# Window scores of 16 tokens, probabilities spread among zeros by DMA and value rows read back from DRAM, in a fused decoder layer

## The chip, the core and the metric

One core of a Trainium2 chip. The metric is device time in microseconds of one execution of the whole program. PE is the matrix engine, DVE the vector engine, ACT the scalar engine, POOL the general one; SP does nothing but wait for semaphores and issue DMAs, one behind the other. Times inside a trace count from the start of its span.

## The reference

64 sequences of 128 tokens by 128 features go through one decoder layer; a second input gives each sequence 77 rows of 96 as context.

```python
local_out  = chunk_attention(x, chunk=16)                # 16 heads of 8 features, windows of 16 tokens
# the same attention over the tokens r, r+3, r+6, ... (r = 0, 1, 2), again in windows of 16
atrous_out = chunk_attention(x taken apart by 3, padded to 43 rows, chunk=16)
x = layernorm(x + linear(local_out + atrous_out, Wo, bo))
x = layernorm(x + cross_attention(x, ctx))               # one head, 77 keys
g = einsum('bsh,ehf->ebsf', x, w_gate)                   # 8 experts, 128 -> 512
u = einsum('bsh,ehf->ebsf', x, w_up)
h = silu(g) * u
y = einsum('ebsf,efh->ebsh', h, w_down)                  # weighted over the experts by a soft router
x = layernorm(x + y_weighted)
```

All is in 32-bit floating point.

## The kernel before

**Tiles.** A group is T = 4 sequences (512 tokens); there are 16 groups. Weights stay on the chip, each split into a high and a low part, so that a 32-bit product of the FFN is three matmuls of 128x512 (`triple`, L548 to L550). The FFN of a group has 32 chunks n (8 experts by 4 pieces of 128), and a chunk has three places: 0 is the gate triple, 1 the up triple, 2 the down triple of an earlier chunk.

**Order.** After a prologue (weights in 24 pieces, attention of group 0), a loop runs the FFN of group g - 1 with the attention of group g in between. The table `AT` gives every attention step of PE, DVE, ACT and POOL a place (n, place); `walk` runs the FFN's part of a place and then the attention steps put there. Each engine follows its own order, and semaphores tie them. Nothing is reordered at run time. SP's order was written out, not in the table. The last FFN runs alone.

**Windows.** The 8 windows of 16 tokens and the windows of the three dilated sequences are held as 9 blocks of 32 tokens (4 local ones, 5 dilated ones; the last is made of the tails of 16, 16 and 10). For scores, POOL expands the queries of a block by head (`qe`, into `Qbd`), so that 128 rows are 4 heads by 32 queries. A bank of PSUM takes four blocks: first a mask matmul, which puts -1e30 where query and key are of different windows (`mrow`, `mcol`, L393), then four 32-bit products of 128x128 (L395; two instructions each). A step `sc` is a bank, two per sequence; `sc_last` is the fifth dilated block of the four sequences.

**Softmax.** DVE takes the maximum and subtracts it (L861, L862), ACT takes exp in `S` (1152 columns per sequence, 32 keys in each row of a block, half of them masked), DVE sums and inverts (`rs`, L878, L879), POOL multiplies (`nm`, L1043), DVE transposes in blocks of 32x32 (`tr`, L887) and PE multiplies with the values (`av`, L476, 32x32 tiles; L is the local part, A the dilated part).

**Values.** `Vst` holds value rows by block and head quarter. After `vn` (PE) and the copy to `vS` (ACT, L669), SP issues 40 DMAs from `vS` to `Vst` on the chip (`spread_values`, L345 and L351).

**Semaphores that matter below:** `pair_done0/1` (a pair of PSUM banks written), `s_ready`, `p_ready`, `prec_ready`, `pn_ready` (scores, exponentials, reciprocals, probabilities ready), `pt_ready` (transposed), `vloc_in`, `vatr_in` (values landed). A step in the loop waits for counts that grow with g.

Of the kernel before, what the change touches and what calls it, by code (L numbers as in the profile page):

```python
# [69 lines left out]
def constants():  # L70
    c = np.zeros((P, C_ALL), np.float32)
    p = np.arange(P)
    c[:, C_ID:C_ID + P] = np.eye(P)
    c[:, C_HEADV:C_HEADV + HEADS] = (np.arange(HEADS)[None] % QUAD) == (p[:, None] // 32)
    c[:, C_HEADQ:C_HEADQ + QUAD] = np.arange(QUAD)[None] == (p[:, None] % 32) // HD
    half = (np.arange(P) % BLK) // CHUNK
    khalf = (np.arange(BANK) % BLK) // CHUNK
    for s in range(2):
        c[s, C_MROW:C_MROW + P] = half == s
        c[s, C_MCOL:C_MCOL + BANK] = np.where(khalf == s, 0.0, MASKED)  # L80
    return c
# [3 lines left out]
JOBS = ["xt", "qk", "vn", "sc_last"] + [f"sc{b}" for b in range(T)]  # L85
JOBS += ["av", "kv", "wo", "x1t", "qx", "sx", "pt", "ax", "x2t", "rt"]
# [4 lines left out]
LOC_DMAS = NLOC * QUAD  # L91
ATR_DMAS = (DIL + 3) * QUAD


def atrous_half(r):
# [45 lines left out]
DVE_ATT_LINKS = 26  # L141
# [3 lines left out]
def build_decoder(nc, x, ctx, cst, WqT, WkT, WvT, WoT, bq, bk, bv, bo, Wxq, Wxk, Wxv, bxq, bxk, bxv,  # L145
# [13 lines left out]
    with ExitStack() as stack:  # L159
# [27 lines left out]
        mrow = sb("mrow", [P, P], BF16)  # L187
        mcol = sb("mcol", [P, BANK], BF16)
# [24 lines left out]
        Pt = late[:, :].rearrange("p (s g j k) -> p s g j k", s=2, g=NQ, j=NBLK)  # L213
# [5 lines left out]
        Vst = sb("Vst", [P, T, NBLK, QUAD, BLK])  # L219
        Vcol = Vst[:, :, :, :, :].rearrange("p b j h (d q) -> p b j q (h d)", q=NQ)  # L220
        qo = sb("qo", [P, (2 * SBLK + T) * P])
        Qbd = qo[:, 0:2 * SBLK * P].rearrange("p (b j h k) -> p b j h k", b=2, j=SBLK, h=QUAD)
        Qbd_last = qo[:, 2 * SBLK * P:].rearrange("p (b h k) -> p b h k", b=T, h=QUAD)
        oT = qo[:, 0:TOK].rearrange("p (b t) -> p b t", b=T)
        big = sb("big", [P, T * NQ * NBLK * BLK])
        S = big[:, :].rearrange("p (b g j k) -> p b g j k", b=T, g=NQ, j=NBLK)
# [15 lines left out]
        cst_in = big[:, 0:C_ALL - C_KEEP]  # L242

        smax = sb("smax", [P, SBLK * NQ])
        prec = sb("prec", [P, 2, NQ * NBLK])
# [14 lines left out]
        params_in = sem("params_in")  # L260
# [41 lines left out]
        def tokens(view, j):  # L302

            if j < NLOC:
                return view[..., BLK * j:BLK * (j + 1)]
            v = view.rearrange("p b (i r) -> p b r i", r=DIL) if len(view.shape) == 3 else \
                view.rearrange("p (i r) -> p r i", r=DIL)
            if j < NLOC + DIL:
                return v[..., j - NLOC, 0:BLK]
            r = j - NLOC - DIL  # L310
            return v[..., r:r + 2, BLK:BLK + CHUNK]
# [5 lines left out]
        def _(sp):  # L317

            for dst, src in ((cs[:, :], cst[:, 0:C_KEEP]), (cst_in, cst[:, C_KEEP:C_ALL]),
# [6 lines left out]
            def load(g, first=False):  # L326
                if not first:
                    sp.wait_ge(pair_done[PAIR["xt"]], done_at("xt", g - 1))
                    sp.wait_ge(xb_ready, 2 * (g - 1) + 1)
# [7 lines left out]
            def spread_values(g, first=False):  # L337

                sp.wait_ge(vS_ready, g + 1)
                if not first:  # L340
                    sp.wait_ge(pair_done[PAIR["av"]], done_at("av", g - 1))
                for j in range(NLOC + DIL):
                    own = slice(BLK * j, BLK * (j + 1)) if j < NLOC else slice(j - NLOC, j - NLOC + DIL * BLK, DIL)
                    for h in range(QUAD):
                        sp.dma_start(Vst[BLK * h:BLK * (h + 1), :, j, h, :], vS[own, :, BLK * h:BLK * (h + 1)])\  # L345
                            .then_inc(vloc_in if j < NLOC else vatr_in, 16)
                for j, half, r in ((NLOC + DIL, 0, 0), (NLOC + DIL, 1, 1), (NBLK - 1, 1, 2)):
                    own = atrous_half(r)
                    for h in range(QUAD):
                        at = BLK * h + CHUNK * half  # L350
                        sp.dma_start(Vst[at:at + len(own), :, j, h, :],  # L351
                                     vS[own[0]:own[-1] + 1:DIL, :, BLK * h:BLK * (h + 1)]).then_inc(vatr_in, 16)

            sp.sem_inc(out_stored, 16)
            load(0, first=True)
            for n in range(PIECES):
                if n == 6:
                    spread_values(0, first=True)
# [774 lines left out]
```

## Time and profile before

| | us |
|---|---|
| median of 3 runs | 1778.49 (1777.84 to 1778.81) |
| profiled execution | 1777.75 |
| its span in the trace | 1775.9 |
| first FFN triple of the loop | at 109.40 |
| one trip of the loop | 105.26 (742.11 to 847.37) |
| packets of all DMAs | 105557, 26.27 MB |

The span is shorter than the execution by 1.85 us, which the trace does not cover. An engine's busy time counts its instructions; matmuls overlap their neighbours, so that a busy PE is not a PE at its peak. The granted clock (PEclk) is a share of full speed, 1.00 in the loop.

### The profile page before, as it was taken

The page shows a single profiled execution, that of the slowest core. Times are in us where ns is not written, and L with a number is a line of the kernel's source. Part 1 is how long each engine was busy: PE and PEld are TensorE (multiplying, and loading weights), DVE is VectorE, ACT ScalarE, POOL GpSimd, SP SyncE. Part 2 cuts the span into 40 slices and gives each one's busy share as a digit, 9 for nine tenths or more (in the row PEclk, how much of TensorE's full clock was granted, in tenths as well). Part 3 has the DMA queues.
Part 4 walks back from the last instruction along what each step waited for, and adds up shares of the span by engine and source line. Part 5 has one row for each costly group of instructions (what it writes and reads, how often), then busy time and mean ns, then how long its engine had stood idle before and what let it go on. Part 6 is the DMA issues. An engine that isn't in the chain of part 4 may idle for free.

```text
span 1775.9 us, 36923 instructions
## 1 busy us (share of the span) xinstructions
PE 1635.2 (92%) x12279; PEld 1314.4 (74%) x12310; DVE 1140.6 (64%) x2091; ACT 1027.2 (58%) x1716; POOL 1174.5 (66%) x892
## 2 busy tenths in 40 slices
PE   5369999999999999999999999999999999999997
PEld 4257778777777877777777777877777787777775
DVE  5247585766758666675766758576675856667643
ACT  2235656565566555656555565656556656565654
POOL 4556676666667667676766667676666766666665
PEclk9579999999999999999999999999999999999999
DMA  2310010100001000000100001010000100000000
GB/s 74 103 30 7 2 27 2 20 7 12 14 0 26 0 19 8 9 17 0 23 3 16 11 8 19 0 20 7 13 14 0 26 0 19 7 1 17 0 6 7
DMA packets 105557, 26.27 MB, mean 15 GB/s; under 512 B 81906, under 2 KB 103348, under 8 KB 105524
## 3 DMA queue, kind: packets, MB, share of 16 engines
q1 hardware_dynamic: 104288, 25.41, 6.4%
q10 hardware_dynamic: 1236, 0.44, 0.1%
q8 instruction: 19, 0.31, 0.1%
q14 instruction: 14, 0.11, 0.0%
HBM read 13.22 MB, written 4.19 MB: 10 GB/s over the span
## 4 chain that ended last, share of the span: by engine, by line
PE 61%; issue 16%; POOL 12%; ACT 5%; DVE 3%; SPq 2%; ACTq 1%; DMA 0%; POOLq 0%; DVEq 0%
PE pair L395 9%; PE ring L548 9%; POOL hL L1072 9%; PE ring L550 8%; PE ring L549 8%; PE y_ps L548 5%; PE y_ps L549 4%; PE y_ps L550 4%; PE pair L476 2%; PE ring L543 2%; PE pair L393 1%; DVE late L887 1%; ACT hH L723 1%; ACT L675 1%; SPq L345 1%
## 5 line engine op out<-in xcount | busy, mean ns | idle before, releaser
L1072 POOL TENSOR_TENSOR hL<-sh,hH 128x512 fp32r<-128x512 f32 x512 | 660.3, 1291 | 443.0 <-ACT hH L723 443.0
L758 ACT ACTIVATE sh<-ring 128x512 f32<-128x512 f32 x512 | 306.6, 599 | 450.3 <-PE ring L550 441.0
L983 DVE TENSOR_TENSOR sh<-sh,ring 128x512 f32<-128x512 f32 x512 | 347.0, 680 | 251.6 <-PE ring L550 242.3
L723 ACT CAST hH<-sh 128x512 fp32r<-128x512 f32 x512 | 313.6, 612 | 56.4 <-DVE sh L983 51.7
L548 PE MATMUL ring<-x2H,wH 128*128 128x512 f32 x512 | 219.1, 428 | 26.2 <-ACT sh L758 15.4
L548 PE MATMUL y_ps<-hH,wH 128*128 128x512 f32 x512 | 225.4, 440 | 17.9 <-POOL hL L1072 17.9
L548 PE MATMUL ring<-xsH,wH 128*128 128x512 f32 x512 | 219.4, 428 | 0.0
L395 PE MATMUL pair<-late,qo 128*128 128x128 f32 x1152 | 191.3, 312 | 17.8 <-ACT vS L669 14.8
L550 PE MATMUL y_ps<-hH,wL 128*128 128x512 f32 x512 | 201.9, 394 | 0.0
L549 PE MATMUL y_ps<-hL,wH 128*128 128x512 f32 x512 | 201.8, 394 | 0.0
L550 PE MATMUL ring<-xsH,wL 128*128 128x512 f32 x512 | 201.6, 394 | 0.0
L549 PE MATMUL ring<-x2L,wH 128*128 128x512 f32 x512 | 201.6, 394 | 0.0
L550 PE MATMUL ring<-x2H,wL 128*128 128x512 f32 x512 | 201.2, 393 | 0.0
L549 PE MATMUL ring<-xsL,wH 128*128 128x512 f32 x512 | 200.5, 392 | 0.0
L395 PEld LDWEIGHTS pair<-late,qo 128*128 128x128 f32 x1152 | 181.9, 196 | 6.5
L1043 POOL TENSOR_TENSOR big<-big,prec 128x1152 f32<-128x1152 f32 x64 | 136.5, 2134 | 46.3 <-DVE prec L879 45.1
L947 DVE TENSOR_TENSOR xsL<-ring,xsH 128x512 fp32r<-128x512 f32 x128 | 88.1, 689 | 112.3 <-ACT xsH L729 110.2
L548 PEld LDWEIGHTS y_ps<-hH,wH 128*128 128x128 f32 x512 | 96.2, 188 | 74.7 <-issue 34.2
L1067 POOL TENSOR_TENSOR xs<-x,cw 128x512 f32<-128x512 f32 x128 | 135.1, 1056 | 8.7 <-DVE cw L941 7.4
L1029 POOL TENSOR_TENSOR qo<-qv,cs 128x1024 f32<-128x1024 f32 x64 | 121.4, 1907 | 18.4 <-PE pair L395 18.4
L729 ACT CAST xsH<-ring 128x512 fp32r<-128x512 f32 x128 | 75.8, 592 | 98.6 <-PE ring L543 98.6
L548 PEld LDWEIGHTS ring<-x2H,wH 128*128 128x128 f32 x512 | 96.9, 189 | 48.5 <-issue 17.1
(135 smaller groups left out, 2736.7 us busy)
## 6 DMA issues: line engine op xcount, KB each, us to landing
Vst<-vS SPq DMA_DIRECT2D x448, 16.0 KB, 1.8
x_in<-in_x SPq DMA_DIRECT2D x16, 256.0 KB, 3.0
out<-yo SPq DMA_DIRECT2D x16, 256.0 KB, 2.3
sh<-in_w_gate SPq DMA_DIRECT2D x8, 256.0 KB, 3.5
Vst<-vS SPq DMA_DIRECT2D x128, 5.5 KB
sh<-in_w_up SPq DMA_DIRECT2D x8, 256.0 KB, 2.9
sh<-in_w_down SPq DMA_DIRECT2D x8, 256.0 KB, 2.9
ctx_in<-in_ctx SPq DMA_DIRECT2D x16, 115.5 KB
```

Of the source, the lines that this page charges most:

```text
L395: ins = nc_pe.matmul(bank[:, n * P:(n + 1) * P], q, k, start=False, stop=(n == len(operands) - 1))
L548: nc_pe.matmul(dst, wH[(slice(None), *w)][:, a:a + P], rh, start=start, stop=False)
L549: nc_pe.matmul(dst, wH[(slice(None), *w)][:, a:a + P], rl, start=False, stop=False)
L550: return nc_pe.matmul(dst, wL[(slice(None), *w)][:, a:a + P], rh, start=False, stop=stop)
L723: sc.copy(hH[:, n % 2, :], sh[:, n % 4, :]).then_inc(hH_ready, 1)
L758: sc.activation(sh[:, n % 4, :], ring[GATE_BANK[n % FC]][:, :], ACT.Silu).then_inc(silu_ready, 1)
L947: ve.tensor_tensor(xsL[:, e % 2, :], xs_ps[:, :], xsH[:, e % 2, :].bitcast(F32), ALU.subtract)\
L983: ve.tensor_tensor(sh[:, n % 4, :], sh[:, n % 4, :], ring[UP_BANK[n % FC]][:, :], ALU.mult)\
L1029: po.tensor_tensor(Qbd[:, b % 2], Qr[:, b, 0:SBLK].unsqueeze(2).broadcast_to([P, SBLK, QUAD, BLK]), headq.unsqueeze(1).unsqueeze(3).broadc ...
L1043: po.tensor_tensor(v, v, prec[:, b % 2, :].unsqueeze(2).broadcast_to([P, NQ * NBLK, BLK]), ALU.mult).then_inc(pn_ready, 1)
L1067: po.tensor_tensor(xs[:, :, :], x2[:, :, :], cw[:, :, e:e + 1].broadcast_to([P, T, P]), ALU.mult)\
L1072: po.tensor_tensor(hL[:, n % 4, :], sh[:, n % 4, :], hH[:, n % 2, :].bitcast(F32), ALU.subtract)\
```

## The change

- **Scores.** No mask. Each window of 16 meets its own 16 keys: the stationary side is 4 heads by 16 queries (64 columns), the moving side 4 head quarters by 16 keys (64 columns); the two windows of a block go to partitions 0 to 63 and 64 to 127 of the same columns. There are 72 such products per group, two instructions each.
- **Softmax.** `S` has half the columns (16 keys in a row). `sm`, `exps`, `rs` and `nm` run for two sequences at a time, twice per group instead of four times, with instructions of the same size.
- **Probabilities.** The half of `big` that came free is `Pw`, zeroed at the start. DMAs from SP (`pd`, two times 8, each 16 partitions by 72 pieces of 64 bytes) put each window's probabilities at its place among the zeros, 32 wide; `tr` reads `Pw` and waits for `p_in`. In each trip a DMA `zr` writes zeros over `Pw` from DRAM once `x2L` is ready.
- **Values.** SP writes `vS` to DRAM by token (4 DMAs of 32 rows) and by dilated sequence (rows of 43, 43 and 42), waits for `rows_out`, and reads back 4 and 12 DMAs into `Vst`.
- **Places.** SP's steps are in the table too, and steps of all engines have other places.
- **Prologue.** SP walks the attention steps between the weight pieces; before, the 40 DMAs of the values stood as one block behind six pieces.

```diff
 AT = {
-    "PE": {("xt",): (0, 0), ("qk",): (1, 0), ("vn",): (1, 2), ("sc_last",): (2, 1), ("sc", 0, 0): (2, 2),
...
-        ("sc", 2, 1): (5, 1), ("sc", 3, 0): (6, 0), ("sc", 3, 1): (6, 0), ("av", 0, "L"): (9, 0),
-        ("av", 0, "A"): (9, 2), ("av", 1, "L"): (10, 0), ("av", 1, "A"): (12, 1), ("av", 2, "L"): (12, 1),
...
+    "PE": {("xt",): (0, 0), ("qk",): (1, 0), ("vn",): (1, 1), ("sc_last",): (2, 1), ("sc", 0): (3, 0),
+        ("sc", 1): (3, 0), ("sc", 2): (5, 0), ("sc", 3): (5, 1), ("av", 0, "L"): (9, 2), ("av", 0, "A"): (11, 0),
+        ("av", 1, "L"): (12, 1), ("av", 1, "A"): (12, 1), ("av", 2, "L"): (14, 0), ("av", 2, "A"): (14, 0),
...
+    "SP": {("zr",): (0, 0), ("vs",): (1, 0), ("xl",): (2, 2), ("vd", "L"): (2, 2), ("vd", "A"): (4, 0),
+        ("pd", 0): (4, 1), ("pd", 1): (8, 1), ("st",): (25, 2)}}
...
+                    elif name == "zr" and not first:
+                        sp.wait_ge(x2L_ready, g)
+                        sp.dma_start(big[:, n_s:2 * n_s], zeros).then_inc(zeros_in, 16)
+                    elif name == "vs":
+
+                        sp.wait_ge(vS_ready, g + 1)
+                        for j in range(NLOC):
+                            sp.dma_start(v_loc[j].rearrange("b k c -> k b c"), vS[BLK * j:BLK * (j + 1)])\
+                                .then_inc(rows_out, 16)
+                        for r in range(DIL):
+                            n = len(range(r, P, DIL))
+                            sp.dma_start(v_atr[r, :, 0:n].rearrange("b k c -> k b c"), vS[r:P:DIL]).then_inc(rows_out, 16)
+                    elif name == "vd":
+                        which, = args
+                        if which == "L":
+                            sp.wait_ge(rows_out, 16 * ROW_DMAS * (g + 1) + 16 * DIL)
...
+                    elif name == "pd":
+                        p, = args
+                        if p:
+                            sp.wait_ge(pt_ready, T * g + 2)
+                        sp.wait_ge(pn_ready[p], g + 1)
+                        v = S[:, 2 * p:2 * p + 2].rearrange("p b j g k -> p (b j g) k")
+                        for s in range(WIN):
+                            for h in range(QUAD):
+                                at = BLK * h + CHUNK * s
+                                src = CHUNK * (QUAD * s + h)
+                                sp.dma_start(Pw[at:at + CHUNK, :, :, s, :].rearrange("p b c k -> p (b c) k"),
+                                             v[src:src + CHUNK]).then_inc(p_in, 16)
...
-                def scores(bank, operands):
-
-                    nc_pe.matmul(bank, mrow[:, :], mcol[:, :], start=True, stop=False)
-                    for n, (q, k) in enumerate(operands):
-                        ins = nc_pe.matmul(bank[:, n * P:(n + 1) * P], q, k, start=False, stop=(n == len(operands) - 1))
+                def scores(bank, b, j, q):
+
+                    for s in range(WIN):
+                        ins = nc_pe.matmul(bank[BLK * 2 * s:BLK * 2 * (s + 1)], q[s], keys(Kq[:, :, b, :], j, s),
+                                           start=True, stop=True)
                     return ins
...
-                        dve.wait_ge(pn_ready, T * g + b + 1)
+                        dve.wait_ge(p_in, 16 * WIN * QUAD * (2 * g + b // 2 + 1))
...
-                                     S[:, b].rearrange("p g j k -> p (g j k)")).then_inc(pt_ready, 1)
+                                     Pw[:, b % 2].rearrange("p c w k -> p (c w k)")).then_inc(pt_ready, 1)
```

On SP, in the loop, before: the load for the next group, the value DMAs, the store of an earlier group.

```order
L330 DMA x_in<-in_x 128x4x128
L331 ISA
L331 DMA ctx_in<-in_ctx 77x4x96
L341 ISA
L345 DMA Vst<-vS 32x4x32 x28
L351 DMA Vst<-vS 11x4x32 x8
L351 DMA Vst<-vS 10x4x32 x4
L335 ISA
L335 DMA out<-yo 128x4x128
```

The same place in the changed kernel, first half (ISA rows are waits).

```order
L349 DMA v_loc<-vS 32x4x128 x4
L353 DMA v_atr<-vS 43x4x128 x2
L353 DMA v_atr<-vS 42x4x128
L339 ISA
L340 ISA
L323 ISA
L323 DMA x_in<-in_x 128x4x128
L324 ISA
L324 DMA ctx_in<-in_ctx 77x4x96
L357 ISA
L359 ISA
L365 DMA Vst<-v_loc 32x16x32 x4
```

And the second half, from the last of the four repeats of the dilated rows (L368, L371, L373) on.

```order
L368 DMA Vst<-v_atr 32x12x32
L371 DMA Vst<-v_atr 16x4x32
L373 DMA Vst<-v_atr 16x8x32
L385 DMA big<-big 16x72x16 x8
L378 ISA
L385 DMA big<-big 16x72x16 x8
L334 ISA
L334 DMA out<-yo 128x4x128
```

The value DMAs now stand in two steps with a wait between (L357 on rows_out), the load stands between these, and the two times 8 DMAs of the probabilities follow on the same queue, the second eight behind a wait (L378).

On DVE, before, around the first transposition (late is where the transposed probabilities go, big holds `S`):

```order
L983 TENSOR_TENSOR sh<-sh,ring 128x512 [waits up_done,silu_ready]
L887 STREAM_TRANSPOSE late<-big 128x1152 [waits pair_done1,pn_ready]
L876 REGISTER_ALU
L878 TENSOR_REDUCE prec<-big 128x36 [waits pn_ready,p_ready]
L794 REGISTER_ALU
L879 RECIPROCAL prec<-prec 128x36 [waits att_link]
L981 REGISTER_ALU
L983 TENSOR_TENSOR sh<-sh,ring 128x512 [waits up_done,silu_ready]
```

The same place in the changed kernel:

```order
L1019 TENSOR_TENSOR sh<-sh,ring 128x512 [waits up_done,silu_ready]
L918 REGISTER_ALU
L923 STREAM_TRANSPOSE late<-big 128x1152 [waits pair_done1,p_in]
L923 STREAM_TRANSPOSE late<-big 128x1152 [waits p_in]
L1017 REGISTER_ALU
L1019 TENSOR_TENSOR sh<-sh,ring 128x512 [waits up_done,silu_ready]
L983 TENSOR_TENSOR xsL<-ring,xsH 128x512 [waits xsH_ready]
```

Two transpositions now stand together and wait for DMAs (p_in) instead of POOL (pn_ready); the FFN's product of chunk 9 (the second L1019) stands behind both.

## Rows read from the trace of the kernel before

**Rows 1.** The page: busy time, share of the span and instructions of each engine.

```profile
PE 1635.2 (92%) x12279; PEld 1314.4 (74%) x12310; DVE 1140.6 (64%) x2091; ACT 1027.2 (58%) x1716; POOL 1174.5 (66%) x892
```

**Rows 2.** Windows of 105 us: length, busy us of each engine, PEclk, DMA share, GB/s.

```profile
345.00:450.00 105.00, 100.79 (x767) 81.19 (x768) 70.46 (x131) 63.50 (x107) 71.22 (x55) 1.00 0.05 11
```

**Rows 3.** Waits of PE: who waited for whom, us in total, times, longest.

```profile
PE ring L548 <- ACT sh L758: 15.4, 15, 1.1
PE pair L395 <- ACT vS L669: 14.8, 14, 1.1
```

**Rows 4.** Timeline of PE, 742 to 848: start, us, operation, [idle before].

```profile
742.11 0.49 PE L548 MATMUL ring<-x2H,wH 128*128 128x512 f32 x1 [0.73 <-DVE x2L L952]
...
753.24 1.53 PE L395 MATMUL pair<-late,qo 128*128 128x128 f32 x8 [1.05 <-ACT vS L669]
...
754.60 0.39 PE L393 MATMUL pair<-mcol,mrow 128*128 128x512 bf16 x1
...
754.82 1.05 PE L395 MATMUL pair<-late,qo 128*128 128x128 f32 x8
...
755.71 0.38 PE L393 MATMUL pair<-mcol,mrow 128*128 128x512 bf16 x1
...
780.00 0.69 PE L476 MATMUL pair<-late,Vst 128*32 128x32 f32 x32
780.62 0.50 PE L548 MATMUL ring<-xsH,wH 128*128 128x512 f32 x1
...
782.66 0.79 PE L476 MATMUL pair<-late,Vst 128*32 128x32 f32 x40
784.49 0.50 PE L548 MATMUL ring<-x2H,wH 128*128 128x512 f32 x1 [1.03 <-ACT sh L758]
...
847.37 0.49 PE L548 MATMUL ring<-x2H,wH 128*128 128x512 f32 x1 [0.72 <-DVE x2L L952]
```

**Rows 5.** Groups of instructions by line in one trip, 742.11 to 847.37.

```profile
L1043 POOL TENSOR_TENSOR big<-big,prec 128x1152 f32<-128x1152 f32 x4 | 8.5, 2134 | 3.0 <-DVE prec L879 3.0
...
L887 DVE STREAM_TRANSPOSE late<-big 128x1152 f32<-128x1152 f32 x4 | 5.4, 1362 | 1.5 <-PE pair L476 1.5
```

**Rows 6.** Timeline of ACT and of SP's queue, 742 to 785.

```profile
747.09 0.39 SPq L330 DMA_DIRECT2D x_in<-in_x  x1
...
748.85 0.86 ACT L660 ACTIVATE qv<-pair,cols 128x44 f32<-128x44 f32 x4
...
752.10 0.59 ACT L669 COPY vS<-pair 128x512 f32<-128x512 f32 x1
752.81 18.05 SPq L345 DMA_DIRECT2D Vst<-vS  x28
770.90 10.19 SPq L351 DMA_DIRECT2D Vst<-vS  x12
```

**Rows 7.** DMA view, windows 753.9:772.1, 772.15:782, 747.9:749.9, 781.9:783.6: packets, MB, share of 16 engines.

```profile
q1 hardware_dynamic: 4032, 0.46, 16.6%
Vst<-vS SPq DMA_DIRECT2D x27, 16.0 KB, 1.8
...
q1 hardware_dynamic: 640, 0.07, 4.8%
...
q1 hardware_dynamic: 847, 0.38, 66.4%
...
q1 hardware_dynamic: 528, 0.26, 53.0%
```

**Rows 8.** Timeline of PE in the prologue, the first value product.

```profile
54.87 0.79 PE L476 MATMUL pair<-late,Vst 128*32 128x32 f32 x40 [10.45 <-DMA Vst<-vS]
```

**Rows 9.** Windows in the prologue (columns as in rows 2).

```profile
21.25:24.66 3.41, 0.44 (x4) 0.25 (x3) 2.98 (x4) 3.41 (x10) 1.85 (x2) 1.00 0.00 0
24.66:28.08 3.42, 2.90 (x12) 2.65 (x13) 0.55 (x1) 0.11 (x1) 3.42 (x3) 0.50 0.33 96
```

More of the change, by code:

```diff
@@ L257, in build_decoder @@
         csum, crec = sb("csum", [P, T]), sb("crec", [P, T])
-        params_in = sem("params_in")
+        zeros = nc.dram_tensor("zeros", [P, n_s], F32, kind="Internal").ap()
+        v_loc = nc.dram_tensor("v_loc", [NLOC, T, BLK, P], F32, kind="Internal").ap()
+        v_atr = nc.dram_tensor("v_atr", [DIL, T, PADT // DIL, P], F32, kind="Internal").ap()
+        params_in, zeros_out, zeros_in, rows_out = (sem(n) for n in ("params_in", "zeros_out", "zeros_in", "rows_out"))
         piece_in = [sem(f"piece_in{n}") for n in range(4)]
@@ L300, in walk, with no_ffn, keys @@
                     run_att("piece", (n,))
-        def tokens(view, j):
+        def no_ffn(n, place):
+            pass
+        def keys(view, j, s):
             if j < NLOC:
[L305 to L311, printed above, removed]
+                return view[..., BLK * j + CHUNK * s:BLK * j + CHUNK * (s + 1)]
+            at = j - NLOC + DIL * CHUNK * s if j < NLOC + DIL else j - NLOC - DIL + DIL * BLK + s
+            return view[..., at:at + DIL * (CHUNK - 1) + 1:DIL]
         block = stack.enter_context(nc.Block())
@@ L317, in _ @@
         def _(sp):
[L319 removed]
+            for dst, src in ((cs[:, :], cst[:, 0:C_KEEP]),
                              (cols[:, 0:1], bq), (cols[:, 1:2], bk), (cols[:, 2:3], bv),
@@ L324, in _, with load, load_piece @@
                 sp.dma_start(dst, src).then_inc(params_in, 16)
[L326 to L329, printed above, removed]
+            def load(g):
                 sp.dma_start(x_in[:, :, :], x[bass.ds(g * T, T)].rearrange("b t d -> t b d")).then_inc(x_loaded, 16)
                 sp.dma_start(ctx_in[:, :, :], ctx[bass.ds(g * T, T)].rearrange("b t d -> t b d")).then_inc(ctx_loaded, 16)
-            def store(f):
-                sp.wait_ge(out_ready, f + 1)
-                sp.dma_start(out[bass.ds(f * T, T)].rearrange("b t d -> t b d"), yo[:, :, :]).then_inc(out_stored, 16)
[L337 to L358, printed above, removed]
-                if n >= 4:
-                    sp.wait_ge(piece_lo, n - 3)
+            def load_piece(n):
                 m, e = n // E, n % E
@@ new lines, in run_att, with step @@
+            def run_att(g, first=False, last=False, before=None):
+                def step(name, args):
+                    if name == "xl" and not last:
+                        sp.wait_ge(pair_done[PAIR["xt"]], done_at("xt", g))
+                        sp.wait_ge(xb_ready, 2 * g + 1)
+                        load(g + 1)
+                    elif name == "zr" and not first:
[13 more added lines that the diff above has]
+                            sp.wait_ge(rows_out, 16 * ROW_DMAS * (g + 1) + 16 * DIL)
+                            if not first:
+                                sp.wait_ge(pair_done[PAIR["av"]], done_at("av", g - 1))
+                        else:
+                            sp.wait_ge(zeros_out if first else zeros_in, 16 if first else 16 * g)
+                        for h in range(QUAD):
+                            own, cut = slice(BLK * h, BLK * (h + 1)), slice(BLK * h, BLK * (h + 1))
+                            if which == "L":
+                                sp.dma_start(Vst[own, 0:NLOC, :, h, :].rearrange("p j b c -> p (j b) c"),
+                                             v_loc[:, :, :, cut].rearrange("j b k c -> k (j b) c")).then_inc(vloc_in, 16)
+                            else:
+                                sp.dma_start(Vst[own, NLOC:NLOC + DIL, :, h, :].rearrange("p j b c -> p (j b) c"),
+                                             v_atr[:, :, 0:BLK, cut].rearrange("r b k c -> k (r b) c")).then_inc(vatr_in, 16)
+                                at = BLK * h + CHUNK
+                                sp.dma_start(Vst[at - CHUNK:at, NLOC + DIL, :, h, :],
+                                             v_atr[0, :, BLK:, cut].rearrange("b k c -> k b c")).then_inc(vatr_in, 16)
+                                sp.dma_start(Vst[at:at + CHUNK, NLOC + DIL:, :, h, :].rearrange("p j b c -> p (j b) c"),
+                                             v_atr[1:DIL, :, BLK:, cut].rearrange("r b k c -> k (r b) c")).then_inc(vatr_in, 16)
+                    elif name == "pd":
[5 more added lines that the diff above has]
+                        for s in range(WIN):
+                            for h in range(QUAD):
+                                at = BLK * h + CHUNK * s
+                                src = CHUNK * (QUAD * s + h)
+                                sp.dma_start(Pw[at:at + CHUNK, :, :, s, :].rearrange("p b c k -> p (b c) k"),
+                                             v[src:src + CHUNK]).then_inc(p_in, 16)
+                    elif name == "st" and before is not None:
+                        store(before)
+                    elif name == "piece" and args[0] + 4 < PIECES:
+                        n, = args
+                        sp.wait_ge(piece_lo, n + 1)
+                        load_piece(n + 4)
+                return step
@@ new lines, in _ @@
+            sp.sem_inc(out_stored, 16)
+            load(0)
+            for n in range(4):
+                load_piece(n)
+            sp.wait_ge(dve_setup, 1)
+            sp.dma_start(zeros, big[:, n_s:2 * n_s]).then_inc(zeros_out, 16)
+            for r in range(DIL):
+                n = len(range(r, P, DIL))
+                sp.dma_start(v_atr[r, :, n:].rearrange("b k c -> k b c"),
+                             big[0:PADT // DIL - n, n_s:n_s + TOK].rearrange("p (b c) -> p b c", b=T)).then_inc(rows_out, 16)
@@ L374, in _ @@
+            walk("SP", None, run_att(0, first=True))
+            walk("SP", no_ffn, run_att(1))
+            with sp.Fori(2, G - 1) as i:
+                walk("SP", no_ffn, run_att(i, before=i - 2))
+            walk("SP", no_ffn, run_att(G - 1, last=True, before=G - 3))
             store(G - 2)
```

202 lines of the change are left out of this document (99 added, 103 removed), and 25 rows, old and new, of the table AT.

## The prediction

> **What bounds the kernel now.** I read the page first: PE is busy 92% of a span of 1775.9 us, the other engines 58 to 66% [rows 1]. The windows then show the same stretch over and over: of each 105 us PE has 100.8 us of work at full clock [rows 2]. One trip of the loop, from the first gate triple of one FFN to that of the next, is 742.11 to 847.37, 105.26 us [rows 4]; there are 15 such trips. I count time in a trip as t from 742.11. The chain of waits says what the missing 4 us are: a wait at the head for x2L, one of 1.05 before the scores, which comes in 14 trips, one of 1.03 in front of gate triple 10, in 15, and two of under 1 us [rows 3, 4]. So the trip is PE's work in program order, and time is lost wherever a step of the attention stands in that order ahead of its data. Work taken off PE counts only if the steps behind it are not late.
>
> **What comes off PE.** Of scores there are nine banks in a trip. A bank with keys side by side takes from 754.82 to 755.71, 0.89 us for 8 instructions; one with keys three apart from 753.24 to 754.60, 1.36; the mask between them 0.22 [rows 4]. Four banks of the first kind and five of the second make 10.4 us, the masks 2.0. After the change the masks are gone and there are 144 instructions of half the columns and half the rows, in two column halves of the array. Upper bound of their price: no overlap of halves and no gain from size, some 10.6 us. Lower bound: the nearest rows with small tiles, 32 av instructions from 780.00 to 780.62 [rows 4], 19 ns each, 2.8 us. I take a quarter of the columns' time at full size (111 ns / 4 = 28 for 64 of them, 171 / 4 = 43 for 80): 5.3 us. PE then has some 7 us less to do ahead of av.
>
> **What comes before av 0 now.** Before, PE reached the place (9,2), to which av 0 L moves, at 782.66, t = 40.55 [rows 4]. Less 7.0 of scores and masks, less 0.9 for av 0 L that stood ahead of it, it would be there at 32.6; walking the order of DVE, ACT and POOL, with their own durations, some 4.4 us of new waits appear at the triples of chunks 6 and 8, since those engines have lost nothing near there: t = 37.1. That is PE's own bound. But av 0 L needs tr 0, and tr 0 now needs p_in, the end of a chain of DMAs that SP issues one after the other. Before, no DMA stood between softmax and transposition.
>
> **The chain on SP.** In order: 4 DMAs of 32 rows and 3 of 43, 43 and 42 rows write V to DRAM; SP waits for rows_out; 16 DMAs read it back; 8 DMAs spread the probabilities; tr 0 waits for the last.
> - Start. ACT finishes qv at 748.85 + 0.86, t = 7.6, and the copy of vS, moved up by a place, takes 0.59 [rows 6]: t = 8.2, SP issues at 8.3.
> - Price of an issue, x. From SBUF to SBUF 18.05 / 28 = 0.64; the x load, which has one side in DRAM, 0.39 [rows 6]. V's DMAs now have one side in DRAM: I take 0.50, bounds 0.39 and 0.64. The first 43-row DMA is issued at 8.3 + 4 x 0.50 = 10.3.
> - Fixed delay. 1.8 from issue to landing [rows 7], of which its 9 packets per engine take 0.1: 1.7.
> - The 43 rows. A DMA does not always use all engines: counting packets, 28 DMAs of 32 rows left 4032 = 28 x (128 + 16); 8 of 11 rows and 4 of 10 rows left 640 = 8 x (44 + 11) + 4 x (40 + 10); x and ctx with 128 and 77 rows left 847 = 512 + 16 + 308 + 11 [rows 7]. The closing packets are 16, 11, 10, 16 and 11: the largest number up to 16 that divides the rows (77 = 7 x 11). 43 is prime: one engine then carries all 172 packets of 512 B. A store of 512-B packets had 528 of them in 53.0% of 1.7 us x 16, 27.3 ns each [rows 7]. So 4.7 us for a DMA, 9.4 for two, since both would fall on one engine. The lower bound is a spread over 16 engines: 0.3 us each. Five counts fit the divisor and none contradicts it, so I take 9.4 + 0.1. rows_out: 10.3 + 1.7 + 9.5 = 21.5.
> - Reading back. 16 issues of 0.50: 29.5. Their landing is needed only by av, later. zeros_in was asked for at the trip's head and does not hold this. POOL's product nm 0 (2.13 us [rows 5]) ends near t = 25 by the same walk, so pd 0 waits for SP alone.
> - pd 0, y each. 16 rows of 72 pieces of 64 B: 72 packets per engine. Packets of 128 B and less took 16.6% of 18.2 us x 16 over 4032, 12.0 ns [rows 7]: 0.86. The issue of a small SBUF-to-SBUF DMA is 0.64 to 10.19 / 12 = 0.85 [rows 6]. I take 0.85; lower bound 0.64. The upper: the 528 packets above kept the engines busy for 53.0% of 1.7 us, 1.7 ns apart; if that was the pace at which packets are made, 1168 of them need 2.0 us. 8 x 0.85 = 6.8, and 1.7 for the last: p_in = 29.5 + 6.8 + 1.7 = 38.0.
> - tr 0, 1.36 [rows 5] and a start of 0.1: av 0 L at 39.5, 2.4 later than PE alone.
>
> **The rest of the trip.** From gate triple 10 to the end it is 847.37 - 784.49 = 62.9 [rows 4]. Ahead of it stands av 0 L (0.62 and 0.2 for the change of shape). Behind it now stands av 0 A (1.0 more); a wait of 0.4 for tr at t = 51 goes, and 0.65 comes at up triple 10, since DVE's product for chunk 9 stands behind tr 0 and tr 1. Together av 0's start + 65.0. So 39.5 + 65.0 = 104.5, against 105.26: 0.75 saved. Break-even is a start at 40.25, p_in at 38.8. The second half: SP may issue pd 1 once tr 1 is done (start + 1.4); 8 x 0.85, 1.7 and a transposition put tr 2 at start + 11.3, and av 2 at (14,0) comes about start + 13 (the 22 chunks from triple 10 on share the 62.9, 2.9 each; four of these, av 0 A and av 0 L's own time): no wait, but little slack.
>
> **Edits at nothing.** The zero reload (1.2 MB) runs while few packets move (DMA share 0.05 [rows 2]) and PE takes no part. Softmax in two halves of two sequences instead of four is as many elements in as many instructions of the same size; POOL and DVE have 30 us of slack in a trip [rows 2], and lose nothing of the chain as long as SP is later. The cross-attention steps moved by a place each stand behind data long there.
>
> **Prologue.** PE waited 10.45 us for V's DMAs at 54.87 [rows 8], and the weight pieces queued behind them on SP. Now pieces and V's steps alternate. The attention of group 0 and the splitting of weights remain; of the 10.45 I credit 2, bounds 0 and 10.
>
> **Sum.** 15 x 0.75 = 11, and 2: 13 less than the profiled run's 1777.75 (its span and 1.85 around it), which is 0.7 under the median. On the median 1778.5 - 13 = 1765.5, say 1765. A measurement can tell 0.2%, 3.6 us, from no change; the gain is small beside the bounds: x alone at 0.64 adds 20 x 0.14 = 2.8 us to a trip and makes a loss of 2 us of it.
>
> The Trainium skill, page "DMA: Bandwidth & Descriptors", section "Why a DMA increments its semaphore by 16 and not by 1", says that a hardware-generated DMA takes the largest number of engines up to 16 that divides the slowest dimension of both sides. The counts of this trace agree (77 rows, 11 closing packets), but no row has a prime number over 16. By the rule the two 43-row DMAs cost what I took; by an even spread the forecast would be the first rival's.
>
> **Rivals.**
> 1. The 43-row DMAs are spread. rows_out at about 10.3 + 1.5 + 1.7 = 13.5, the read-back issued by 21.5, pd 0 waits for POOL until 25, p_in 33.5, and PE's own 37.1 decides: trip 102.1, 3.2 saved; 1778.5 - 47 - 2 = 1729. Against it speak the packet counts; for it only that none of them is prime.
> 2. The other side: pd's 64-B packets cost more than 0.85 us per DMA. From y = 0.94 on the trip is longer than before. At 1.15 av 0 starts at 41.9 and pd 1 makes tr 2 about 0.8 late: +2.4 a trip, 1812. At 2.0 it is +16 a trip, over 2000. In its favour: no row has 1168 packets in one DMA, 64-B pieces on both sides, or eight such in a row; against it, 128-B packets ran at 12 ns each when spread out. Long waits of PE would add to it: after a window of the prologue in which PE worked 0.44 of 3.41 us, the next was granted 0.50 [rows 9], the lower of the two levels, 1.2 GHz.
> 3. Issues with a DRAM side cost 0.64: av 0 starts at 42.3, +2 a trip, 1807 with the prologue.
> 4. The change does not do what it says: score instructions in two halves do not overlap. PE's bound rises by 5 to some 42 at 10.6 us, 1.9 a trip over the chain's; at 8 us it is still hidden behind tr 0. I hold it for unlikely.
>
> **Chances.** The forecast case 0.33 (with its own range 1750 to 1778), of it 0.05 within 0.2%; rival 1 0.22; rival 2 0.27; rivals 3 and 4 0.13; none of these 0.05. Faster 0.28 + 0.22 + 0.02 = 0.52; within 0.2% 0.05 + 0.03 = 0.08; slower 0.27 + 0.13 = 0.40. The range runs from below rival 1 (1715, for fewer of the new waits) to 1850, which leaves out the dear end of rival 2.
>
> **What the profile after would show.** The forecast: PE waits for DVE's transposition once a trip, some 2 us, at av 0 L; SP's queue idle between the seventh V DMA and the first read-back for 9 us or so; pd issues 0.85 apart. Rival 1: that idle time is under 3 us and PE does not wait at av 0. Rival 2: pd issues over 0.94 apart, a second wait at av 2. Rival 3: read-backs 0.64 apart. Rival 4: L430 over 8 us a trip. What would make the prediction wrong is above all a chain on SP that is shorter or longer than 30 us.

## The result and the profile after

| | before | changed |
|---|---|---|
| median, us | 1778.65 | 1853.88 (1850.15 to 1855.48) |
| ratio, 95% interval | | 1.042 (1.0402 to 1.0439) |
| span of the profiled execution | 1775.9 | 1851.6 |
| first FFN triple of the loop at | 109.40 | 114.98 |
| the 15 trips together | 1579.9 | 1650.1 |

The change costs 75 us: 70 in the trips and 5.6 in the prologue; the FFN that runs alone at the end is as long as before. The forecast, 1765, was on the wrong side, and 1850, the end of the range, lay 4 us short.

The page of the changed kernel, the parts that answer to [rows 1], with its chain of work below. PE's busy time is 40 us less (a slower clock, below, gives part of the saving back), a smaller share of a longer span. On the chain stand SP's issues of the probabilities (L385) and their transfers, which were nowhere before.

```profile
PE 1594.8 (86%) x13318; PEld 1247.7 (67%) x13318; DVE 1057.1 (57%) x1962; ACT 999.2 (54%) x1684; POOL 1108.2 (60%) x876
...
PE 36%; POOL 17%; issue 15%; SPq 14%; DMA 10%; DVE 5%; ACT 3%; POOLq 0%; ACTq 0%; DVEq 0%
SPq L385 13%; DMA big<-big 9%; POOL hL L1115 7%; PE ring L586 6%; POOL qo L1067 6%; PE ring L588 5%; PE ring L587 5%; PE y_ps L586 3%; PE y_ps L587 3%; PE y_ps L588 3%; DVE late L923 2%; PE pair L514 2%; POOL big L1086 2%; PE ring L581 1%; DVE x2L L988 1%
```

One trip on PE, from the timeline, as in [rows 4]: its first triple, the wait before up triple 6, av 0 L, av 0 A, and the first triple of the next trip.

```profile
778.71 0.49 PE L586 MATMUL ring<-x2H,wH 128*128 128x512 f32 x1 [0.73 <-DVE x2L L988]
...
808.25 0.79 PE L586 MATMUL ring<-xsH,wH 128*128 128x512 f32 x1 [2.88 <-DVE sh L1019]
...
822.52 0.71 PE L514 MATMUL pair<-late,Vst 128*32 128x32 f32 x32 [3.85 <-DVE late L923]
...
828.58 0.80 PE L514 MATMUL pair<-late,Vst 128*32 128x32 f32 x40
...
888.80 0.49 PE L586 MATMUL ring<-x2H,wH 128*128 128x512 f32 x1 [0.72 <-DVE x2L L988]
```

The trip is 110.1 us, and av 0 L comes at t = 43.8 (t counts from the trip's first triple, 778.71). SP's queue in the same trip, as in [rows 6], without the twelve dilated read-backs; each row is a group of issues, with the time from the first to the end of the last:

```profile
786.81 1.76 SPq L349 DMA_DIRECT2D v_loc<-vS  x4
788.62 7.49 SPq L353 DMA_DIRECT2D v_atr<-vS  x3
796.50 0.41 SPq L323 DMA_DIRECT2D x_in<-in_x  x1
797.10 0.33 SPq L324 DMA_DIRECT2D ctx_in<-in_ctx  x1
799.56 1.91 SPq L365 DMA_DIRECT2D Vst<-v_loc  x4
...
807.52 8.88 SPq L385 DMA_DIRECT2D big<-big  x8
```

POOL's product, whose end these DMAs need too, and DVE, which waits for them, from their timelines:

```profile
805.34 2.15 POOL L1086 TENSOR_TENSOR big<-big,prec 128x1152 f32<-128x1152 f32 x1 [2.66 <-DVE prec L915]
...
820.91 1.38 DVE L923 STREAM_TRANSPOSE late<-big 128x1152 f32<-128x1152 f32 x1 [4.51 <-DMA big<-big]
```

Up to 807.52 this is the chain as forecast: reading back starts at t = 20.9 (21.5), the probabilities' DMAs at 28.8 (29.5); POOL's product ends at 807.49, t = 28.8, as well. From there to the transposition it is 13.4 us, where the forecast had 8.5.

### The profile page after: what moved, and what is told of

It is laid out like the page before. It is cut to its first block, busy times and chain, and to the rows that moved or that the text cites. A ratio compares the mean times of both kernels' runs of the same rounds, so it can differ in the third digit from the quotient of the medians.

```text
span 1851.6 us, 38442 instructions
## 1 busy us (share of the span) xinstructions
PE 1594.8 (86%) x13318; PEld 1247.7 (67%) x13318; DVE 1057.1 (57%) x1962; ACT 999.2 (54%) x1684; POOL 1108.2 (60%) x876
## 4 chain that ended last, share of the span: by engine, by line
PE 36%; POOL 17%; issue 15%; SPq 14%; DMA 10%; DVE 5%; ACT 3%; POOLq 0%; ACTq 0%; DVEq 0%
SPq L385 13%; DMA big<-big 9%; POOL hL L1115 7%; PE ring L586 6%; POOL qo L1067 6%; PE ring L588 5%; PE ring L587 5%; PE y_ps L586 3%; PE y_ps L587 3%; PE y_ps L588 3%; DVE late L923 2%; PE pair L514 2%; POOL big L1086 2%; PE ring L581 1%; DVE x2L L988 1%
## 5 line engine op out<-in xcount | busy, mean ns | idle before, releaser
L1019 DVE TENSOR_TENSOR sh<-sh,ring 128x512 f32<-128x512 f32 x512 | 348.2, 680 | 376.3 <-PE ring L588 291.6
L586 PE MATMUL ring<-xsH,wH 128*128 128x512 f32 x512 | 229.7, 449 | 43.6 <-DVE sh L1019 41.6
L588 PE MATMUL ring<-xsH,wL 128*128 128x512 f32 x512 | 207.4, 405 | 0.0
L587 PE MATMUL ring<-xsL,wH 128*128 128x512 f32 x512 | 207.2, 405 | 0.0
L587 PE MATMUL ring<-x2L,wH 128*128 128x512 f32 x512 | 206.9, 404 | 0.0
L588 PE MATMUL ring<-x2H,wL 128*128 128x512 f32 x512 | 206.5, 403 | 0.0
L514 PE MATMUL pair<-late,Vst 128*32 128x32 f32 (+1 forms) x4608 | 85.0, 227 | 106.6 <-DVE late L923 106.6
L923 DVE STREAM_TRANSPOSE late<-big 128x1152 f32<-128x1152 f32 x64 | 84.4, 1357 | 156.0 <-DMA big<-big 156.0
L514 PEld LDWEIGHTS pair<-late,Vst 128*32 128x32 f32 x4608 | 77.6, 156 | 129.4 <-DVE late L923 66.5
L586 PEld LDWEIGHTS ring<-xsH,wH 128*128 128x128 f32 x512 | 99.9, 195 | 79.3 <-DVE sh L1019 50.9
L430 PE MATMUL pair<-late,qo 128*64 128x64 f32 x2304 | 102.1, 248 | 26.1 <-issue 15.7
```

The lines of the kernel that those rows point to most:

```text
L514: ins = nc_pe.matmul(dst[BLK * q:BLK * (q + 1)], Vcol[:, b, j, q, :], p[:, q], start=(b == 0 and j == 0), stop=(b == T - 1 and j == NBLK - 1))
L586: nc_pe.matmul(dst, wH[(slice(None), *w)][:, a:a + P], rh, start=start, stop=False)
L587: nc_pe.matmul(dst, wH[(slice(None), *w)][:, a:a + P], rl, start=False, stop=False)
L588: return nc_pe.matmul(dst, wL[(slice(None), *w)][:, a:a + P], rh, start=False, stop=stop)
L923: ve.transpose(Pt[:, b % 2].rearrange("p j g k -> p (j g k)"), Pw[:, b % 2].rearrange("p c w k -> p (c w k)")).then_inc(pt_ready, 1)
L1019: ve.tensor_tensor(sh[:, n % 4, :], sh[:, n % 4, :], ring[UP_BANK[n % FC]][:, :], ALU.mult)\
```

## The experiments

Three theories of the lost time at av 0: A, the number of packets sets the price of the probabilities' DMAs; B, eight DMAs on the chip cost that whatever their pieces; C, the values' way through DRAM ahead of them sets the time. Theory D is about another wait, the one before up triple 6: DVE is late there, because its instructions last longer beside POOL's.

**e1_wmajor: one run per row instead of 72.**

```diff
-        Pw = big[:, n_s:2 * n_s].rearrange("p (s c w k) -> p s c w k", s=2, c=NBLK * NQ, w=WIN)
+        Pw = big[:, n_s:2 * n_s].rearrange("p (w s c k) -> p w s c k", s=2, c=NBLK * NQ, w=WIN)
...
-                                sp.dma_start(Pw[at:at + CHUNK, :, :, s, :].rearrange("p b c k -> p (b c) k"),
-                                             v[src:src + CHUNK]).then_inc(p_in, 16)
+                                sp.dma_start(Pw[at:at + CHUNK, s].rearrange("p b c k -> p (b c k)"),
+                                             v[src:src + CHUNK].rearrange("p c k -> p (c k)")).then_inc(p_in, 16)
...
-                        ve.transpose(Pt[:, b % 2].rearrange("p j g k -> p (j g k)"),
-                                     Pw[:, b % 2].rearrange("p c w k -> p (c w k)")).then_inc(pt_ready, 1)
+                        ve.transpose(Pt[:, b % 2].rearrange("p j g (w k) -> p (j g) w k", w=WIN),
+                                     Pw[:, :, b % 2].rearrange("p w c k -> p c w k")).then_inc(pt_ready, 1)
```

> Edit: Pw is laid out with the window outermost, so that each of the probabilities' DMAs is 16 rows of one run of 4608 B (16 packets) in place of 16 rows of 72 runs of 64 B (1152 packets); the transposition reads the strided view. Same bytes, same number of DMAs, same waits. Theory A (the number of packets sets the price of a DMA of the probabilities): the eight are issued some 0.5 us apart instead of 1.1, p_in comes near t = 35 instead of 42, av 0 starts within 1 us of PE's own arrival (t near 40), the wait of 3.85 us there is gone and the clock stays at 1.00; a trip of 105 to 107 us, the total 1765 to 1800. Theory B (the price is that of eight DMAs on the chip, whatever their pieces: fixed delays and back pressure): no change, 1850 to 1856. Theory C (what stands ahead of them on SP, the values' way through DRAM, sets the time): p_in moves by less than 2 us, 1825 to 1850.

Measured: 1743.93 us, ratio to before 0.9813 (0.9797 to 0.983), 110 us less than the changed kernel and outside what A gave, on the good side. Trips of 103.5 (A: 105 to 107); the prologue is 13 us shorter, which A's total had left out. B and C fall: with the same eight DMAs, started at the same t = 28.8, the wait at av 0 is gone. SP's timeline, then the DMA view (how many, KB, us to landing; 5.1 in the changed kernel), then PE's timeline:

```profile
751.55 4.99 SPq L385 DMA_DIRECT2D big<-big  x8
```

```profile
big<-big SPq DMA_DIRECT2D x8, 72.0 KB, 2.5
```

```profile
722.74 0.49 PE L586 MATMUL ring<-x2H,wH 128*128 128x512 f32 x1 [0.73 <-DVE x2L L988]
...
752.28 0.50 PE L586 MATMUL ring<-xsH,wH 128*128 128x512 f32 x1 [2.89 <-DVE sh L1019]
...
762.63 0.70 PE L514 MATMUL pair<-late,Vst 128*32 128x32 f32 x32
...
766.25 0.79 PE L514 MATMUL pair<-late,Vst 128*32 128x32 f32 x40
...
826.18 0.49 PE L586 MATMUL ring<-x2H,wH 128*128 128x512 f32 x1 [0.73 <-DVE x2L L988]
```

PE reaches av 0 L at t = 39.9 and does not wait there. So 39.9 is its own bound, and the changed kernel loses 3.9 us at this place. The clock is at 1.00 between av 0 L and av 0 A here. Behind the wait of 2.89 it falls to 0.50 once in nine of the 15 trips, but that costs nothing: where it does not fall, PE waits longer for ACT and POOL further on (0.6 and 1.0 us, against 0.3 to 0.6), and all trips but the first take 103.3 to 103.6.

**e5_half: as many packets per DMA, half the bytes, twice the DMAs.**

```diff
-                                sp.dma_start(Pw[at:at + CHUNK, :, :, s, :].rearrange("p b c k -> p (b c) k"),
-                                             v[src:src + CHUNK]).then_inc(p_in, 16)
+                                for u in (slice(0, HD), slice(HD, CHUNK)):
+                                    sp.dma_start(Pw[at:at + CHUNK, :, :, s, u].rearrange("p b c k -> p (b c) k"),
+                                                 v[src:src + CHUNK, :, u]).then_inc(p_in, 16)
...
-                        dve.wait_ge(p_in, 16 * WIN * QUAD * (2 * g + b // 2 + 1))
+                        dve.wait_ge(p_in, 16 * 2 * WIN * QUAD * (2 * g + b // 2 + 1))
```

> Edit: each DMA of the probabilities is sent as two, of 72 runs of 32 B in a row of 64 B: as many packets in each as before, half the bytes, twice as many DMAs. Theory A (packets): each of the 16 still takes 1.1 to 1.3 us, p_in comes 9 to 11 us later, PE waits for tr 0 that much longer and for tr 2 too: a trip of 125 to 135 us, the total 2080 to 2230. If bytes set the price: the 16 take together what the 8 took, no more than 16 issues of 0.64 us, and the total stays within 1850 to 1870.

Measured: 2116.57 us in one run, trips of 126 to 127: A. The DMA view of a burst of the changed kernel, 808.8 to 818.82 (packets, MB, share of 16 engines):

```profile
q1 hardware_dynamic: 9336, 0.59, 74.1%
```

The same of this kernel, 793.6 to 811.74:

```profile
q1 hardware_dynamic: 18680, 0.59, 47.8%
```

9336 packets in 10.02 us are 1.07 ns apart; 18680 in 18.14 us 0.97 ns. The same bytes take nearly twice as long, at less than two thirds of the engines' busy share. The pace is by the packet, and it is not the time for which a packet keeps an engine busy (12.7 and 7.4 ns of 16 engines by these rows, that is 0.79 and 0.46 ns apart if they were full): the engines are not full.

**e2b_queues: the same DMAs from two queues.**

```diff
+                    elif name == "pd":
...
+                        act.wait_ge(pn_ready[p], g + 1)
+                        act.wait_ge(zeros_out if first else zeros_in, 16 if first else 16 * g)
...
+                        for s in range(1, WIN):
+                            for h in range(QUAD):
...
+                                act.dma_start(Pw[at:at + CHUNK, :, :, s, :].rearrange("p b c k -> p (b c) k"),
```

> Edit: the four DMAs of the second window of each pair go out from ACT's queue, at its steps (6,0) and (10,0), behind a wait for the zeros; the other four stay on SP. ACT is held by its four issues, so the total says little; what counts is how many packets of 64 B start in a us while both queues issue. If the making of packets on one queue is the limit (0.9 in a ns), two queues together reach up to 1.45 in a ns, where 16 engines at 11 ns a packet are full. If the engines, or what lies behind both queues, are the limit, it stays at 0.9 to 1.0 in a ns. Total 1800 to 1880 in either case.

Measured: 1900.84 us in one run, more than expected, since ACT was held longer than I had thought (PE waits 113.8 us for ACT's `sh`). The DMA view of a burst, 819.4 to 828.5, both queues:

```profile
q10 hardware_dynamic: 4668, 0.29, 39.6%
q1 hardware_dynamic: 4672, 0.30, 37.0%
```

That is 0.97 ns apart, but ACT begins to issue 0.9 us after SP and ends 2.4 us after it, so that in this stretch only SP's packets move at first and only ACT's at the end. What counts is the time in which both move, 821.2 to 826.0:

```profile
q1 hardware_dynamic: 3437, 0.22, 51.3%
q10 hardware_dynamic: 3145, 0.20, 46.9%
```

And one queue in the middle of the changed kernel's burst, 811 to 818:

```profile
q1 hardware_dynamic: 6961, 0.44, 80.0%
```

6582 packets in 4.8 us are 0.73 ns apart (1.37 in a ns), with the engines busy for 98% of the time; 6961 in 7.0 us are 1.01 ns apart, at 80%. In the first bursts of the 15 trips it is 0.72 to 0.82 from two queues and 0.94 to 1.08 from one. So the first theory of this experiment holds: one queue makes packets more slowly than the engines could take them, and two together come near the 1.45 of full engines. Whether the queue or the engine that issues on it sets that pace is not shown.

**e3_rows: the value stores split.**

```diff
-ROW_DMAS = NLOC + DIL
+ROW_DMAS = NLOC + 2 * DIL
...
-                            sp.dma_start(v_atr[r, :, 0:n].rearrange("b k c -> k b c"), vS[r:P:DIL]).then_inc(rows_out, 16)
+                            for a, z in ((0, BLK), (BLK, n)):
+                                sp.dma_start(v_atr[r, :, a:z].rearrange("b k c -> k b c"),
+                                             vS[r + DIL * a:r + DIL * (z - 1) + 1:DIL]).then_inc(rows_out, 16)
```

> Edit: each store of 43, 43 and 42 value rows to DRAM is split in one of 32 rows and one of 11, 11 and 10. Nothing else. If a 43-row DMA runs on one engine, rows_out comes some 6 to 7 us earlier and SP is through with reading back near t = 22. Theory A: the first DMA of the probabilities then waits for POOL's product, which ends at t near 28.8 as before, so av 0 starts at most 0.5 us earlier: 1840 to 1856. Theory C (the values' way through DRAM sets the time): av 0 starts 6 us earlier, PE's wait there goes, 1765 to 1790.

Measured: 1849.64 us (ratio 1.0401, 1.0375 to 1.0426), so no gain in the trips (109.9 in the mean). In a trip that starts at 773.50:

```profile
783.41 4.48 SPq L354 DMA_DIRECT2D v_atr<-vS  x6
788.27 0.41 SPq L323 DMA_DIRECT2D x_in<-in_x  x1
788.87 0.33 SPq L324 DMA_DIRECT2D ctx_in<-in_ctx  x1
789.42 1.91 SPq L367 DMA_DIRECT2D Vst<-v_loc  x4
...
802.30 24.16 SPq L387 DMA_DIRECT2D big<-big  x16
```

Reading back starts at t = 15.9, 5 us earlier, so the stores of 43 rows were slow as forecast; but the probabilities' DMAs still start at 28.8, since POOL's product ends there. C falls here too: in the changed kernel two chains end together at 28.8, and shortening one gains nothing (e8, below, shortens the other).

**e4_wmajor_ln and e8_ln: the normalisation elsewhere.**

```diff
-                    if n == 3 and before is not None:
+                    if n == 10 and before is not None:
                         finish_y(before)
```

On top of e1:

> Edit, on top of the layout with the window outermost: DVE normalises the output of the group before (four instructions) at chunk 10 instead of chunk 3, where POOL's two expansions of queries now run beside it. Theory D: an instruction of this kind on DVE that begins while POOL works lasts until POOL's instruction ends (0.34 us alone, 1.93 beside a 1.90 of POOL), so DVE is 3 to 4 us late, and PE's wait of 2.89 before up triple 6 is its result. Then that wait falls under 1 us, a trip comes to 100.6 to 102, the total to 1700 to 1722. Rival: DVE is late there by its own order (two softmax passes and the FFN's products), and the normalisation only moves the wait elsewhere: a trip of 103 to 104, the total 1738 to 1748.

On the changed kernel itself:

> Edit: the same move of the normalisation to chunk 10, in the changed kernel as it is, with the DMAs of 72 runs of 64 B. By theory A av 0's start is set by these DMAs, and they start when SP has read back the values, so the time won before up triple 6 is lost again at av 0, where PE's wait grows from 3.85 to some 6.5 us: no gain, 1845 to 1862, and slower still if the longer wait lowers the clock for longer. If DVE's lateness were what makes the changed kernel slow, a trip would lose 2 to 3 us: 1805 to 1825.

Measured: e4 1729.04 us (0.9718, 0.9702 to 0.9735), e8 1852.69 (1.042, 1.0403 to 1.0438). Timelines of the changed kernel, DVE's normalisation and POOL's expansions:

```profile
797.20 5.57 DVE L862 TENSOR_SCALAR yo<-yo,mv,rstd 128x128 f32<-128x128 f32 x4
...
797.69 3.75 POOL L1067 TENSOR_TENSOR qo<-qv,cs 128x1024 f32<-128x1024 f32 x2
```

Instructions of this line and tile, shortest, median and longest in ns, in the changed kernel and then in e4:

```profile
L862 DVE TENSOR_SCALAR yo<-yo,mv,rstd x64: 339/1319/1931, 246.5 to 1848.6; 128x128 f32<-128x128 f32 x64
```

```profile
L862 DVE TENSOR_SCALAR yo<-yo,mv,rstd x64: 333/1090/1335, 249.0 to 1727.0; 128x128 f32<-128x128 f32 x64
```

In the changed kernel's trip each of the four ends 0.08 or 0.09 us behind the end of an instruction of POOL. In e4 they are still long (median 1090 ns), but no wait of PE hangs on them. PE's wait before up triple 6 falls from 2.88 to 1.24 in both, not under 1 as theory D had it. No run separates the lengthening from the four instructions as such, but a row of e4 speaks for it: DVE stands idle ahead of its first sum for longer than four of 0.34 would take there.

```profile
535.72 1.35 DVE L913 TENSOR_REDUCE prec<-big 128x72 f32<-128x1152 f32 x1 [2.68 <-ACT big L712]
```

So theory D accounts for 1.64 of the 2.88 at most; the rest hangs on DVE's order (e10). In e4 that makes a trip 101.8. In e8 the wait at av 0 grows from 3.85 to 5.49 and the time stays, as theory A had it: POOL's product now ends at 803.93, t = 26.8, but SP starts the probabilities' DMAs at 28.7, since it reads back until then.

```profile
801.77 2.16 POOL L1086 TENSOR_TENSOR big<-big,prec 128x1152 f32<-128x1152 f32 x1 [0.60 <-DVE prec L915]
```

```profile
805.89 8.95 SPq L385 DMA_DIRECT2D big<-big  x8
```

The total of e4 missed its range by 7 us: five of the 15 trips take 103.4, since the clock falls once in each, behind two waits of PE in a row (0.60 and 1.00 us), and no wait comes behind them that could take it up. The same two waits stand in the nine trips of 101.8, without a fall; why only five have it is not shown. The stretches before and after, in one of the five:

```profile
545.06:548.47 3.41, 1.82 (x8) 0.89 (x7) 2.32 (x3) 2.53 (x5) 1.80 (x2) 1.00 0.67 103
548.47:551.93 3.46, 3.46 (x10) 2.74 (x9) 3.38 (x5) 1.11 (x2) 3.06 (x3) 0.53 0.00 0
```

**e9_rows_too and e10_sm1: on top of e4.** e9 has e3's edit as well; e10 moves one step of DVE besides:

```diff
-        ("sm", 1): (5, 0), ("rs", 1): (8, 0), ("tr", 0): (8, 1), ("tr", 1): (8, 1), ("tr", 2): (12, 1),
+        ("sm", 1): (5, 1), ("rs", 1): (8, 0), ("tr", 0): (8, 1), ("tr", 1): (8, 1), ("tr", 2): (12, 1),
```

> Edit, on top of the layout with the window outermost and the normalisation at chunk 10: the stores of 43, 43 and 42 value rows split in 32 and 11, 11 and 10. By theory A SP's chain is not the last one now: in a trip SP already waits some 6 us for POOL's product, so the trips stay at 101.8 (103.4 where the clock falls once); only the prologue, where weight pieces queue behind these stores, gets 2 to 3 us shorter. Total 1724 to 1731, against 1729 without this edit. Theory C (the values' way sets the time): over 1 us less a trip, under 1715.

> Edit, on top of the same with split stores: DVE's second softmax step (sm 1) stands behind the FFN product of chunk 5 instead of ahead of it. PE's wait of 1.2 us before up triple 6 ended with that product, so it goes; the second exp on ACT starts at most 0.7 us later, and the waits of 0.6 and 1.0 behind it grow by that at most. Shown if a trip without a fall of the clock takes 100.6 to 101.5 us; with fewer waits in a row the clock should fall in fewer of the 15 trips. Total 1705 to 1725. Rival: the three waits are one delay, ended by ACT's two loads of tables around the second exp; then what goes before up triple 6 comes back behind it, a trip stays at 101.6 to 102, the total at 1724 to 1731.

Measured: e9 1727.94 us, trips as in e4, the loop begins 4.4 us earlier (forecast 2 to 3). e10 1706.98 us, ratio to before 0.9604 (0.9588 to 0.962): the fastest here, 70 us under before. Its trips are 101.1, and the clock is at 1.00 in all of them but the first, which takes 102.8; the wait before up triple 6 is gone, one of 0.79 comes at the down triple behind it, and the two further on are 0.40 and 0.99. So its rival is right in part: some of the wait came back.

## Why the prediction was wrong, point by point

- **PE's saving: some 5.4 us for 7.0.** The forecast's 12.4 for scores and masks took one bank of each kind for all nine; counted from each start to the next, waits left out, the rows of before give 11.4 (with seven of the nine masks, which is what the trace has). The 144 instructions take 6.3, from start to start 6.0 (forecast 5.3). Rival 4 is out. The group of the changed kernel's trip:

```profile
L430 PE MATMUL pair<-late,qo 128*64 128x64 f32 x144 | 6.3, 244 | 1.2 <-issue 1.0 <-POOL qo L1067 0.2
```

- **PE's own arrival at av 0: 39.9 for 37.1.** 1.6 us of this is the saving. New waits ahead of av 0 are 3.5 us in the trip shown, where the walk had 4.4; 2.88 of them stand before up triple 6 (theory D), where no row of before showed one. Behind that wait the clock falls to the lower level, 1.2 GHz, and the FFN's products ahead of av 0 take 1.9 us more than before: with av 0 L's 0.6 gone from ahead of it, 40.55 - 5.4 - 0.6 + 3.5 + 1.9 is some 39.9. The fall is no cost of its own, though. In two trips of the changed kernel without it PE reaches av 0 just as late, with new waits of 4.6 and 4.8: the other engines set the arrival, as the walk had it, only later. The stretch behind the wait:

```profile
808.10:811.40 3.30, 3.15 (x7) 2.48 (x8) 1.38 (x3) 3.13 (x4) 2.91 (x3) 0.50 0.49 45
```

- **The chain on SP up to the probabilities: right, with a wrong reason for its end.** Read-backs were issued some 0.5 apart, and the 43-row DMAs ran on one engine: 20.9 for 21.5. From 790 to 796 the packets kept about one sixteenth of the 16 engines' time busy:

```profile
q1 hardware_dynamic: 225, 0.11, 6.8%
```

  Rivals 1 and 3 are out. SP's queue was not idle for 9 us, though, as the signs had it: the three issues themselves took 7.49. And POOL's product ends at 28.8 and not near 25, above all because DVE's sum stood behind the slow normalisation (26.8 in e8, where that is moved).
- **pd 0, y = 0.85: here the forecast failed.** 13.4 us for the eight from the first issue, against 8.5. The step took 12.0 ns [rows 7], a packet's busy time on its engine, as the distance between packets on it, as if one queue kept all 16 engines full, and found it confirmed by the issue cost of small DMAs. One queue does not: its packets come some 1.0 ns apart, 16 ns on each engine, and only two queues fill the engines (e2b). Over the whole burst it is 1.07 ns, 1.25 us for a DMA of 1152 packets and 16 closing ones; SP issued them 8.88 / 8 = 1.11 apart. Of the 13.4 us, 1.3 pass before the first packet, 10.0 are packets (forecast 6.8), and 2.0 pass from the last of them to DVE's start; the forecast had 1.7 for both ends. The 0.7 us gained ahead of them subtracted, av 0 comes 4.3 later than forecast.
- **The rest of the trip: 66.3 for 65.0.** The long wait lowers the clock. Between av 0 L and av 0 A the same work takes 6.06 us, in e1 3.62. The stretches of the changed kernel around its wait:

```profile
818.60:822.50 3.90, 0.08 (x1) 0.00 (x0) 1.59 (x2) 0.58 (x1) 1.38 (x2) 0.90 0.03 2
822.50:828.60 6.10, 6.08 (x47) 4.41 (x47) 2.91 (x4) 1.10 (x2) 2.29 (x2) 0.50 0.41 37
```

  0.50 is the lower level, 1.2 GHz; before, the loop was at 1.00. In e1, without this fall, the rest of the trip takes 63.6. The forecast had noted it in rival 2 and left it out of the sum.
- **The second half:** tr 2 ends 15.2 us after av 0's start (11.3), and av 2 waits only 0.15 in this trip, since PE is late by the slow clock as well.
- **Prologue: 5.6 longer for 2 shorter.** av waits 22.16 and 13.84 us there for the same eight DMAs, twice; in e1 the loop begins at 101.6, 7.8 before that of the kernel before. The forecast's prologue had nothing for these DMAs.

Together 15 x 5.5 and 7.6 are 90 us, against 89 from 1765 to 1854. Rival 2 named the mechanism and its threshold (y = 0.94), with a chance of 0.27; at the measured pace it gave 1812 and more, without the clock and the prologue. The two sides of the change can now be told apart: all the rest of it is worth 34 us of gain (e1 against before), the runs of 64 B cost 110.

## What to carry to other kernels

Count the packets of a DMA, not its bytes, and price them by the pace at which they follow each other in a burst from one queue; the busy time of a packet on its engine in a sparse stretch is too low a price. From two queues the same packets came faster, at the cost of the time for which the second engine was held issuing them. When a layout makes a DMA scatter short runs, look for a layout that makes them one run and let the reading engine take the stride: here the transposition read the strided view in the same 1.3 us. And before shortening a chain, see what ends beside it: two that end together hide each other, as POOL's product and SP's read-back did.

## What the runs showed of the hardware

- DMA packets of 32 and 64 B between places on the chip came 0.97 to 1.07 ns apart over 16 engines from one queue, whatever their size (e5 and the changed kernel), with the engines busy for 48 to 80% of the time; from two queues at once they came 0.73 ns apart, with the engines busy for 98% (e2b).
- Issues on SP got longer one behind the other while earlier packets still moved: the three stores of 43, 43 and 42 rows took 0.73, 2.39 and 4.28 us, together 7.49 with the gaps, six smaller ones 4.48 (e3). What holds an issue up is not shown.
- A tensor_scalar of DVE on 128x128 takes 0.34 us alone and up to 1.93 when a POOL instruction of 1.90 runs beside it; moving it to a place where PE does not wait for it was worth 15 us (e1 to e4), and one softmax step of DVE moved after it another 21 (e9 to e10). The Trainium skill, page "SBUF — State Buffer", section "Terms", says that DVE and GpSimd share a port pair which is locked for a whole instruction, so that the loser waits; these durations agree with it.
- Behind two waits of PE of no more than 0.60 and 1.00 us the clock fell to the lower level in five of 15 trips of e4, and in nine, with the same waits, it did not; in the kernel before it stayed at 1.00 with waits of 1.05 and 1.03, further apart, in every trip, and so it did in e10 with 0.40 and 0.99 at the same place.
